# A wavelet, row and spectral kernel: 67-column band, quarter-tile products and a middle part kept on chip

### What is the reference?

```python
# layer 0: wavelet-guided diffusion, 1x1 convolution over channels, layer norm over channels, relu
aW, dW = dwt_last(x)                       # 8-tap db4, every other sample: 512 -> 259
u_LH, u_HL = dwt_h(aW)[1], dwt_h(dW)[0]
g = 1 / (1 + (u_LH**2 + u_HL**2 + 1e-8) / K**2)
u = x + up(g * u_LH) + up(g * u_HL)        # linear resize back to 512 x 512
t = einsum('bchw,oc->bohw', u, conv_w) + conv_b
x = relu(layernorm_over_channels(t) * ln_w + ln_b)
# layer 1: Hartley transform, 20 x 20 modes, channel products with w1, transform back, blur, mask
xh = dht_2d(x)[:, :, :20, :20]             # cos/sin sums along w, then along h
n = lambda a: roll(flip(a, (-2, -1)), (1, 1), (-2, -1))    # mode (-k1, -k2)
e = lambda a, b: einsum('bixy,ioxy->boxy', a, b)
m = 0.5 * (e(xh, w1) - e(n(xh), n(w1)) + e(xh, n(w1)) + e(n(xh), w1))
y = dht_2d(zero_padded(m)) / (512 * 512)
y = gaussian_9_taps(y)                     # along batch, channel, h and w, edges repeated
out = y * (abs(fftfreq(512)) <= 0.25)
```

### What does the change do?

Three parts. The bands along w are 67 columns wide instead of 96. The row stage's products use 64 x 64 tiles, two halves of the contraction side by side with two halves of the output, each with the batch's own 64 x 64 channel matrix in place of the 128 x 128 block matrix; the channel layout of the row stage becomes (batch, channel) instead of (channel, batch) throughout, and VectorE does the scale and shift of the last unit. The middle part sums along h in four tiles of 32 modes, pairs the modes with a small matrix (`fold`), multiplies each mode by 64-column weights, blurs the channels with a matrix (`blur_c`) and fills `bb` from SBUF; the scratch tensors for modes are gone, the weights and spectrum are loaded earlier, and 8 idle matmuls instead of 32 stand ahead of the output stage.

```diff
-    dwt_w = np.zeros((128, CH, 2, WIN))          # WIN = 96
+    dwt_w = np.zeros((128, CH, 2, BAND))         # BAND = 67
...
-    last = pe.matmul(psum[64 * e:64 * e + 64, 4 + 2 * f + t, ws:ws + WIN], zs[s][:, m, at:at + 64],
+    last = pe.matmul(psum[64 * e:64 * e + 64, 4 + 2 * f + t, 64 * m:64 * m + BAND], zs[s][:, m, at:at + 64],
                      dwt_w[:, m, f, :], start=(m == 0), stop=(m == CH - 1), skip_group_check=True)
...
-            def products(n, tile, g):
+            def products(n, tile, g, arrived=None):
...
-                for m in range(CH):
-                    for hh in range(2):
-                        at = 256 * (m % 2) + 128 * hh
-                        last = pe.matmul(psum[:, 2 * g + m // 2, at:at + 128],
-                                         tile[:, 2 * g + hh, 128 * m:128 * m + 128], wmix, start=True, stop=True)
+                for hh in range(2):
+                    for m in range(CH):
+                        for b in range(2):
+                            for e in range(2):
+                                at = C * (CH * hh + m)
+                                w = 128 * m + 64 * e
+                                last = pe.matmul(psum[64 * e:64 * e + 64, 2 * g + b, at:at + C],
+                                                 tile[64 * b:64 * b + 64, 2 * g + hh, w:w + 64],
+                                                 wcol[64 * b:64 * b + 64, :], start=True, stop=True)
...
-                pool.tensor_tensor(wide, wide, spread(rstd[s][:, 8 * g:8 * g + 8, :], [(2, 8), (0, C), (1, 2)]), ALU.mult)\
-                    .then_inc(vn_done, 1)
+                pool.tensor_tensor(v, v, spread(rstd[s][:, 16 * g:16 * g + 16], [(1, 16), (0, C)]), ALU.mult).then_inc(vn_done, 1)
...
-                dve.tensor_reduce(var[s], sq[s].rearrange("p t (o b) -> p t b o", b=2), axis=AX.X, op=ALU.add).then_inc(summed, 1)
+                dve.tensor_reduce(var[s], sq[s], axis=AX.X, op=ALU.add).then_inc(summed, 1)
...
-            def along_h_part(m, cs):
...
-                    last = pe.matmul(psum[:, 0, MODES * k2:MODES * k2 + WIN], ft[:, m, at:at + 128], dft_h[:, m, cs, k2, :],
...
+            def along_rows(m):
...
+                            last = pe.matmul(psum[32 * j:32 * j + 32, 5 + q // 4, 128 * (q % 4):128 * (q % 4) + 128],
+                                             dft_h[:, m, cs, i, :], ft[m][:, at:at + 128],
...
+                        last = pe.matmul(psum[64 * s:64 * s + 64, b, 80 * q:80 * q + 80], xp[:, q, 64 * b:64 * b + 64],
+                                         fold[:, min(q, 1), s, :], start=True, stop=True)
...
-                pe.matmul(psum[0:16, g % 4, :], pmix[:, GM * g:GM * g + GM, :].rearrange("p m b -> p (m b)"),
-                          w_ring[v % 3][:, at:at + GM, :].rearrange("p m o -> p (m o)"), start=True, stop=True).then_inc(mode_done, 1)
+                        last = pe.matmul(psum[64 * j:64 * j + 64, 2 + a // 8, at:at + 2], w_tiles[a // 2][:, i % FIFTH, :],
+                                         pmix[:, i, :], start=True, stop=True)
...
+                            last = pe.matmul(psum[0:MODES, MB[j][r], 128 * e + 64 * b:128 * e + 64 * b + 64],
+                                             msb[64 * j:64 * j + 64, a, :, b], blur_c[64 * j:64 * j + 64, :], start=True, stop=True)
...
-            for t in range(1, 9):
-                dve.wait_ge(chan, 3 + t)
-                dve.scalar_tensor_tensor(mbl[t % 2][0:100], mpad[0:100, :, t:t + C], g9[t], mbl[1 - t % 2][0:100], ALU.mult, ALU.add)\
-                   .then_inc(chan, 1)
...
-                    queue.dma_start(bb[p:p + MODES, c:c + MODES, :],
-                                    mb_dram[min(ga + gb + sh, 1)].rearrange("a c b o -> c a (b o)")).then_inc(bb_in, 16)
+                    queue.dma_start(bb[p:p + MODES, c:c + MODES, :].rearrange("p k n -> p (k n)"),
+                                    mo[min(ga + gb + sh, 1)][0:MODES, :]).then_inc(bb_in, 16)
```

More of the change, by code:

```diff
@@ L14 @@
 BAND = 67
-WIN = 96
 RG = 16
@@ L34 @@
 FIRST = 16
-IDLE = 32
+IDLE = 8
 OUTS = 8
@@ L39 @@
 FIFTH = 80
-GM = 8
+ORDER = [0, 10, 1, 19] + [k for q in range(1, 5) for k in (2 * q, 20 - 2 * q, 2 * q + 1, 19 - 2 * q)]
 def constants():
@@ L85, in constants @@
     dft_w = dft_w.transpose(1, 0, 2, 3).reshape(128, CH, KC)
-    dft_h = np.zeros((128, CH, 2, MODES, WIN))
-    for k2 in range(MODES):
+    dft_h = np.zeros((128, CH, 2, MODES, 32))
+    for i, k2 in enumerate(ORDER):
         ang = a * pos[:, :, None] * k
         sh = a * (k + k2)
-        dft_h[:, :, 0, k2, :MODES] = (np.cos(ang) - np.sin(ang + sh)).transpose(1, 0, 2)
-        dft_h[:, :, 1, k2, :MODES] = (-np.sin(ang) - np.cos(ang + sh)).transpose(1, 0, 2)
+        dft_h[:, :, 0, i, :MODES] = (np.cos(ang) - np.sin(ang + sh)).transpose(1, 0, 2)
+        dft_h[:, :, 1, i, :MODES] = (-np.sin(ang) - np.cos(ang + sh)).transpose(1, 0, 2)
+    fold = np.zeros((128, 2, 2, 4, MODES))
+    for kind, partner in enumerate(((0, 1, 3, 2), (1, 0, 3, 2))):
+        for j in range(4):
+            for k1 in range(MODES):
+                for s in range(2):
+                    fold[32 * j + k1, kind, s, j, k1] += 1
+                    fold[32 * partner[j] + (-k1) % MODES, kind, s, j, k1] += 1 - 2 * s
     g = gauss()
@@ L99, in constants @@
     basis = np.concatenate([np.cos(ang), np.sin(ang)]) @ blur.T
+    blur_c = np.zeros((C, C))
+    for i in range(C):
+        for t in range(9):
+            blur_c[min(max(i + t - 4, 0), C - 1), i] += g[t]
+    blur_c = np.concatenate([blur_c, blur_c])
     syn_h = stacked((basis / (N * N)).reshape(SB, 128, CH).transpose(0, 2, 1).reshape(SB, N))
@@ L134, in build @@
     AX = mybir.AxisListType
-    g9 = [float(v) for v in gauss()]
-    near = sum(g9[:5])
+    near = float(sum(gauss()[:5]))
     f32r = mybir.dt.float32r
@@ L207, in build @@
         pre = arena_t[:, top[0]:top[0] + (PRE - 1) * LOW].rearrange("p (a b) -> p a b", b=LOW)
-        sq = [carve(16, 128) for _ in range(2)]
+        sq = [carve(32, C) for _ in range(2)]
         ring_end = top[0]
         assert (PRE - 1) * LOW <= 2 * 16 * 128
[L211 to L214, removed]
+        var = [carve(32) for _ in range(2)]
@@ L215, in build @@
+        std = [carve(32) for _ in range(2)]
+        rstd = [carve(32) for _ in range(2)]
+        yp_top = top[0]
+        yp = [carve(16, C) for _ in range(YPS)]
         tt = [[carve(CH, 2, 128) for _ in range(2)] for _ in range(2)]
         fs = [carve(2, 128) for _ in range(2)]
[L217 to L223, removed]
@@ L237, in build @@
[L237 to L240, removed]
+        after_rows = top[0]
+        dft_h = carve(CH, 2, MODES, 32)
+        fold = carve(2, 2, 4 * MODES)
+        blur_c = carve(C)
+        spare = [carve(KC * 128) for _ in range(2)]
+        at = lambda n, size: arena_t[:, n:n + size]
+        second = ring_top
+        third = ring_top + KC * 128
+        assert keep_top + KC * 128 <= ring_top and third + KC * 128 <= ring_end and second + KC * 128 <= ring_top + RING * CH * 128
@@ L241, in build @@
+        starts = (keep_top, second, third)
+        ft = [spare[0]] + [at(n, KC * 128) for n in starts]
+        w_tiles = [v.rearrange("p (m o) -> p m o", o=C) for v in [spare[1], spare[0]] + [at(n, FIFTH * C) for n in starts]]
+        top[0] = yp_top
+        xp = carve(5, 128)
+        pmix = carve(400, 2)
+        msb = carve(10, MODES, 2)
+        assert top[0] <= yp_top + 3 * 16 * C
+        top[0] = yp_top + 3 * 16 * C
         bb = carve(SB, NIMG)
-        assert top[0] <= p2_top
+        stage = carve(N)
@@ L243, in build @@
+        stage_w = carve(WIDE)
+        assert top[0] <= after_rows
+        mo = [at(third + s * MODES * NIMG, MODES * NIMG) for s in range(2)]
         top[0] = keep_top
@@ L245, in build @@
         ot = [carve(CH, WIDE) for _ in range(OUTS)]
[L246 to L249, removed]
+        assert top[0] <= yp_top
         dwt_in = sem("dwt_in")
@@ L294, in build @@
         tail_in = sem("tail_in")
-        ft_in = [[sem(f"ft_in{i}_{j}") for j in range(2)] for i in range(CH)]
+        ft_in = [sem(f"ft_in{i}") for i in range(CH)]
         spec = sem("spec")
-        flip = sem("flip")
-        pair_in = sem("pair_in")
+        vb_last = sem("vb_last")
+        vn_last = sem("vn_last")
+        xp_copied = sem("xp_copied")
+        xp_copied_v = sem("xp_copied_v")
+        paired = sem("paired")
         pm = sem("pm")
@@ L301, in build @@
         mode_done = sem("mode_done")
-        diag_done = sem("diag_done")
-        diag_out = [sem(f"diag_out{i}") for i in range(2)]
+        m_copied = sem("m_copied")
+        m_copied_v = sem("m_copied_v")
+        blurred = sem("blurred")
+        mo_done = sem("mo_done")
+        mo_done_v = sem("mo_done_v")
         syn_in = sem("syn_in")
         bb_zero = sem("bb_zero")
-        mb_out = sem("mb_out")
         bb_in = sem("bb_in")
@@ L444, in _ @@
             rows(0)
+            load_fifth(0)
```

(163 more changed lines are left out.)

155 lines of the change are left out of this document (55 added, 100 removed).

### What did one profiled run look like?

One profiled execution on the slowest core, in us unless ns is written; L12 is line 12 of the kernel. 1 busy time (PEld: TensorE's weight loads), 2 busy tenths in 40 slices (PEclk: granted clock), 3 DMA queues, 4 the chain that ended last, 5 costly groups with the idle time before them and its releaser, 6 DMA issues.

```text
span 2383.8 us, 79559 instructions
## 1 busy us (share of the span) xinstructions
PE 2234.0 (94%) x29084; PEld 1916.9 (80%) x29084; DVE 1817.3 (76%) x2000; ACT 1506.7 (63%) x2532; POOL 1233.2 (52%) x916
## 2 busy tenths in 40 slices
PE   6999999999999969999999999999999998777775
PEld 6999999999999967888888888888888887324554
DVE  4777777777777748888888889888888884119775
ACT  3555555555555547777777777777777774226664
POOL 1222222222121208888888888888888886003221
PEclk9999999999999989999999999999999999888766
DMA  4666566666666667777666666666666665629998
GB/s 138 209 211 211 208 210 209 212 207 212 207 211 208 213 237 235 224 220 218 223 224 221 220 222 224 222 219 220 223 224 222 221 223 216 246 55 281 292 290 269
DMA packets 328177, 521.74 MB, mean 219 GB/s; under 512 B 19686, under 2 KB 226342, under 8 KB 309970
## 3 DMA queue, kind: packets, MB, share of 16 engines
q1 hardware_dynamic: 289250, 484.65, 62.3%
q10 hardware_dynamic: 38896, 36.67, 4.5%
HBM read 340.84 MB, written 179.99 MB: 218 GB/s over the span
## 4 chain that ended last, share of the span: by engine, by line
PE 83%; DMA 5%; SPq 4%; DVE 3%; issue 3%; ACT 1%; ACTq 1%; POOL 0%; DVEq 0%; POOLq 0%
PE banks L1099 21%; PE banks L1013 19%; PE banks L1028 14%; PE banks L1088 10%; PE banks L1069 9%; PE banks L1058 6%; DMA out<-arena 3%; SPq L495 2%; PE banks L1159 2%; PE banks L1132 1%; SPq L493 1%; DVE ust L945 1%; PE banks L1177 1%; DVE arena L952 1%; DMA low_scratch<-arena 1%
## 5 line engine op out<-in xcount | busy, mean ns | idle before, releaser
L540 POOL TENSOR_TENSOR arena<-arena 128x1024 f32<-128x1024 f32 x256 | 487.0, 1902 | 141.1 <-DVE arena L877 141.1
L1099 PE MATMUL banks<-arena 128*128 128x128 f32 x4096 | 526.5, 282 | 3.2 <-DMA arena<-x 3.2
L1099 PEld LDWEIGHTS banks<-arena 128*128 128x128 f32 x4096 | 478.4, 192 | 62.5 <-issue 50.2
L544 POOL TENSOR_TENSOR arena<-arena 128x1024 f32<-128x1024 f32 x256 | 505.0, 1973 | 20.1
L525 POOL TENSOR_TENSOR arena<-arena 128x518 f32<-128x518 f32 x128 | 165.4, 1292 | 646.6 <-DVE arena L816 646.6
L1013 PE MATMUL banks<-arena 128*64 128x134 f32 (+1 forms) x8192 | 491.3, 276 | 2.7 <-ACT arena L617 2.7
L847 DVE SCALAR_TENSOR_TENSOR banks<-arena,banks 128x512 f32<-128x512 f32 x512 | 361.1, 752 | 148.1 <-PE banks L1099 148.1
L1013 PEld LDWEIGHTS banks<-arena 128*64 128x64 f32 x8192 | 470.4, 136 | 2.9 <-issue 2.9
L816 DVE RECIPROCAL arena<-arena 128x518 f32<-128x518 f32 (+1 forms) x136 | 448.2, 3296 | 4.6
L1028 PE MATMUL banks<-arena 128*64 128x96 f32 x8192 | 363.2, 246 | 2.6 <-DVE arena L812 2.6
L693 ACT ACTIVATE arena<-arena 128x1024 f32<-128x1024 f32 x256 | 269.8, 1054 | 135.9 <-DVE arena L847 135.8
(11 more groups left out here) (86 smaller groups left out, 2009.7 us busy)
## 6 DMA issues: line engine op xcount, KB each, us to landing
arena<-x SPq DMA_DIRECT2D x256, 1024.0 KB, 5.3
out<-arena SPq DMA_DIRECT2D x128, 510.0 KB, 3.3
out<-arena SPq DMA_DIRECT2D x128, 385.5 KB, 3.4
low_scratch<-arena ACTq DMA_DIRECT2D x128, 259.0 KB, 2.6
arena<-low_scratch SPq DMA_DIRECT2D x127, 259.0 KB, 2.9
out<-arena SPq DMA_DIRECT2D x128, 129.0 KB, 7.3
arena<-w_modes SPq DMA_DIRECT2D x5, 2560.0 KB, 8.7
f_scratch<-arena SPq DMA_DIRECT2D x256, 40.0 KB
```

Of the source, the lines that this page charges most:

```text
L540: pool.tensor_tensor(wide, wide, spread(rstd[s][:, 8 * g:8 * g + 8, :], [(2, 8), (0, C), (1, 2)]), ALU.mult)\
L544: pool.tensor_tensor(by_channel, by_channel, spread(lnq, [(2, C), (0, 8), (0, 2)]), ALU.add).then_inc(vb_done, 1)
L1099: last = pe.matmul(psum[:, 2 * g + m // 2, at:at + 128], tile[:, 2 * g + hh, 128 * m:128 * m + 128], wmix, start=True, stop=True)
```

### How fast was the old version?

| what | value |
|---|---|
| time, median of 3 runs | 2386.51 us (2385.15 to 2387.27) |
| profiled execution: time, span | 2385.59 us, 2383.8 us |
| busy share of the span | PE 94%, PEld 80%, DVE 76%, ACT 63%, POOL 52% |
| chain that ended last, by engine | PE 83%, DMA 5%, SPq 4%, DVE 3%, issue 3% |
| chain, by line | L1099 (products) 21%, L1013 (along h) 19%, L1028 (along w) 14%, L1088 (w spectrum) 10%, L1069 (upsample) 9%, L1058 (mix) 6% |
| instructions of those lines | L1099 x4096, L1013 x8192 (134 columns most), L1028 x8192 (96 columns), both half tiles |
| DMA share of 2160 to 2384 us (output) | 0.94, at 287 GB/s |

### What was predicted before the run?

TensorE was taken to bound the wavelet and row stages, with VectorE and GpSimd close behind in the latter, and DMA trips and one matmul group the middle. 2386 - 75 - 50 - 65 gave about 2196; predicted 2200 us, 2125 to 2280.

### Did it help?

New time over old: 0.9219, so faster.

The changed kernel takes 2200.98 us (median of 4 runs, 2196.39 to 2201.92) against 2386.69 us: a ratio of 0.9219, interval 0.9203 to 0.9235. The profiled execution has a span of 2199.8 us.

What follows compares the result with a forecast made beforehand.

Steps and rivals of the forecast that it cites:

- 75, 50 and 65 us: Gains forecast for the wavelet stage, the row stage and the part between the stages and the output, in that order.
- The wavelet stage goes by the band's columns, 50 to 100 us: Wavelet stage: matmul time goes nearly by columns, 29 to 35 ns at 67 columns; gain 50 to 100 us, 75 taken.
- Quarter-tile products take about half of the time if the four quarters run side by side: Row stage: 64 quarter-tile instructions replace 16 in 2.05 us, in about half the time; 50 us off, from nothing to 85.
- The floor of 8.0 us: Row stage: VectorE and GpSimd stop the gain near 8.0 us a unit, against 8.7 before.
- The rebuilt middle saves 65 us: Between rows and output: mode products, scratch trips, blur steps and issue shrink to short matmuls and copies; 65 us off.
- The mode products: Middle part: the 45.2 us group becomes 800 small instructions of some 30 ns, about 25 us.
- The spectrum's way through scratch: Middle part: scratch stores and loads shrink to short matmuls and copies; the 11.8 us spectrum load shortens to a last strip.
- The blocks' way: Middle part, towards the output: blur steps and scratch trips shrink; a load of the blocks like the 9.3 us one stays.
- The way to the other side: Row stage: issue holds products at over 50 ns, 3.4 us a group, adding about 340 us, near 2590; chance of slower 0.03.

### Why was the prediction right in its sum, and which terms were mis-sized?

The forecast was 2200 us and the kernel took 2201, a gain of 7.8%. **The main cause is the narrower band along w together with the quarter-tile products:** with both put back the kernel took 2352.2 us, so the two are worth 151 of the 186 us gained, and the rebuilt middle part alone about 35. With the 96-column band put back alone it took 2292.3 us, 91 us more; with the products put back on the full array alone 2266.1 us, 65 us more. (The two single steps add up to 5 us more than both together; the wavelet stage alone differs by as much between traces, 724 to 729 us with the same code.) The forecast had 75, 50 and 65 us: two terms were taken too small and one nearly twice too large. That the sum came within 1 us is luck, since the errors cancel.

1. *The wavelet stage goes by the band's columns, 50 to 100 us.* Right. TensorE bounds the stage before and after (677 of 680 us busy after the change), and VectorE had room for it (581 of 680 us after). The along-w pass of one image, 64 instructions, fell from 2.63 to 1.87 us in the timeline (to the start of the next pass), 41 to 29 ns an instruction; the forecast put them between 29 and 35 ns and took the middle of the gain. Over 128 images the shorter passes alone make 97 us; the stage gained 85 in the traces, and part of the rest went into TensorE's waits for ScalarE and the image loads, 8.5 us in the stage against 2.7 before.

2. *Quarter-tile products take about half of the time if the four quarters run side by side, and VectorE and GpSimd then stop the gain near 8.0 us a unit.* Right in the first half, nearly so in the second. A group went from 16 instructions in 2.05 us to 64 in 1.16 us, or 18 ns each. The products' busy time fell by 227 us in all (526.5 to 300.0 us), and the row stage by 65: the rest became idle time of TensorE, which is busy 876 of 1000 us there, while VectorE is at 942 and GpSimd at 929 of 1000. The unit of four rows went from 8.62 us (1103.2 / 128) to 8.11 us. With the full-array products put back, TensorE is busy for all of the stretch and the unit is 8.59 us. The floor of 8.0 us isn't what the forecast's own rows give: VectorE's 944 us in 1060 make 7.7 us a unit, and its 942 us in 1000 after the change 7.6. The unit stays above that because VectorE still waits for products (50.0 us in 55 waits from 850 to 1750 us), and the upsampling ahead of these products waits for ScalarE (108.7 us in 110 waits). So the trace shows a chain through VectorE, ScalarE and TensorE at the limit, not VectorE alone; that a different order of work would bring the unit nearer to 7.6 us wasn't tried.

   The Trainium skill, in "TensorEngine Tiling (Array Packing)", section Performance Considerations, says that copying out of PSUM may become the bottleneck after a fourfold speedup of TensorE. The trace points the same way at 1.8 times: the adds that read PSUM are 678 of VectorE's 942 us.

3. *The rebuilt middle saves 65 us.* This step failed: it saved 33 us by the traces, and about 35 us by the run that keeps it alone. The mechanism, scratch trips replaced by short matmuls, was right; the size was off at three places:
   - The mode products were put at 800 instructions of 30 ns, 25 us. They took 41.5 us, because they ran at the granted clock of 0.50, the lower of TensorE's two levels (1.2 of 2.4 GHz), to which it fell while the engine was busy with nothing but these two-column matmuls. At the lower clock they took 52 to 55 ns each (192 in 10 us, 80 in 4.37 us); at a clock of 1.00, seen for the first two microseconds of the group, 29 ns each, as forecast. That is 16 us of the missing 32. It isn't the wait ahead of them: with TensorE kept at work through that wait, the products began at a clock of 1.00, fell to 0.50 within about two microseconds and took the same 41.6 us. One 512-column matmul after each 80 instructions didn't bring the clock back either, and made the group 18 us longer. No run kept the whole group at full clock, so the 16 us stay an estimate, from 800 at 29 ns.
   - The spectrum's way through scratch was to shorten to a last strip. The strip's load did come down to 8.9 us from 11.8, but two stores of 13.1 and 7.6 us came onto the chain ahead of it, where the kernel before had one of 1.5 us. The new order of loads puts weight loads and spectrum loads of up to 2560 KB each into the same time. With the later weight loads left out, the middle was 11 us shorter in the trace. A store still took 4.8 us then; that the spectrum loads crowd it is likely, but no run shows it.
   - The blocks' way was to be cheap but for one load. From the end of the mode products to the first output matmul it still takes 33 us, against 42. The first half came as forecast: from the products' end to the first block load 6.0 us instead of 17.9, with matmuls and copies in place of blur steps on VectorE and scratch trips. The loads themselves take 21.5 us on the chain instead of 18.3: 15.4 us of issues on SyncE's queue, most of about 2.5 us, and then 6.1 us to the landing, against 9.0 and 9.3 us before. Reading from SBUF instead of DRAM went with a shorter landing and a longer issue (eight loads in 17.3 us, against 11.2).

4. *The way to the other side, products held by instruction issue at over 50 ns.* It didn't come: the products ran at 18 ns. The output stage was left as it was, at 242 us against 240.

What stays open: why the clock falls under the mode products. The runs show that it does so with TensorE fully busy, and also after 38 us at a clock of 1.00, in the run that kept it at work ahead of them. The half tile by itself isn't the reason: the wavelet stage runs on the same 128 x 64 tiles with 67 and 134 columns, and its clock is 1.00 over 680 us. Which property of these matmuls matters wasn't tried.

### What carries over to other kernels?

A stage that TensorE bounds pays for fewer columns nearly in proportion; a stage where other engines are close behind pays at most down to the next engine's busy time (here the unit of four rows came to 8.1 us, with VectorE busy for 7.6 of them), so read that first and cut the gain there. Where small matmuls replace a few wide ones, count them at the clock that they will get, and look whether the loads that are moved earlier land on top of a store that the chain waits for.

### What did the runs show of the hardware?

- Two-column matmuls on half tiles took 29 ns an instruction at a granted clock of 1.00 and 52 to 55 ns at 0.50, and the clock went to 0.50 under them although TensorE was busy without a gap; it stayed there for some 39 us, to the end of the group.
- 64 x 64 tiles with 64 columns: 64 instructions with their weight loads in 1.16 us, 18 ns each, against 16 in 2.05 us for the same product on the full array. The Trainium skill, in "TensorE: Matmul & The Clock Gate", section Wait — 56ns, not 53.3ns?, gives a floor of about 25 ns between matmul starts however few the columns. Over four quarters the trace goes below it, and the measurement decides.
- DMAs from SBUF to SBUF that fill 20 partitions took about 2.5 us each to issue on one queue when several stood behind one another (eight in 17.3 us; the same blocks from DRAM eight in 11.2 us).
